# Rows, query and key weights and moments of the second stage fetched in the first stage's tail

**Profile.** One profiled execution on the slowest core, in us unless ns is written; L12 is line 12 of the kernel. 1 busy time (PEld: TensorE's weight loads), 2 busy tenths in 40 slices (PEclk: granted clock), 3 DMA queues, 4 the chain that ended last, 5 costly groups with the idle time before them and its releaser, 6 DMA issues. The chain is left out here.

```text
span 1622.3 us, 25885 instructions
## 1 busy us (share of the span) xinstructions
PE 1475.7 (91%) x7290; PEld 1197.3 (74%) x7290; DVE 1100.0 (68%) x1723; ACT 917.6 (57%) x1590; POOL 466.5 (29%) x402
## 2 busy tenths in 40 slices
PE   4799999999999999589999999999589999999875
PEld 3677777778778777468788778888468788887664
DVE  5778888888888878266626636645367777776776
ACT  5677767777777766137226235244146666666664
POOL 0111111111111112200040041220536666666444
PEclk9899999999999999889999999999889999999998
DMA  7667666776667765241112012024159999999886
GB/s 242 236 229 229 225 224 228 227 230 232 227 224 230 232 222 192 98 153 40 40 52 71 32 39 65 26 58 172 49 169 259 273 265 267 267 267 252 261 263 201
DMA packets 102773, 294.94 MB, mean 182 GB/s; under 512 B 18498, under 2 KB 36931, under 8 KB 95554
## 3 DMA queue, kind: packets, MB, share of 16 engines
q1 hardware_dynamic: 82722, 256.24, 47.1%
q0 software_dynamic: 20000, 38.10, 11.1%
HBM read 255.94 MB, written 34.41 MB: 179 GB/s over the span
## 5 line engine op out<-in xcount | busy, mean ns | idle before, releaser
L507 DVE TENSOR_TENSOR xa_ctx_lo<-xa_raw,xa_ctx_hi 128x1024 fp32r<-128x1024 f32 x256 | 338.5, 1348 | 61.3 <-ACT xa_ctx_hi L359 60.1
L359 ACT ACTIVATE xa_ctx_hi<-xa_raw 128x1024 fp32r<-128x1024 f32 x256 | 266.1, 1060 | 142.6 <-DMA xa_raw<-ctx_cols 66.4
L2103 DVE TENSOR_TENSOR ex_w_lo<-w_raw,ex_w_hi 128x1024 fp32r<-128x1024 f32 (+1 forms) x96 | 169.8, 1774 | 74.5 <-ACT ex_w_hi L1988 73.6
L1933 POOL DMA_INDIRECT out<-ex_y,shared_near_pair x64 | 132.3, 2067 | 114.6 <-DMA out<-ex_y,shared_near_pair 57.7
L1988 ACT ACTIVATE ex_w_hi<-w_raw 128x1024 fp32r<-128x1024 f32 (+1 forms) x96 | 142.0, 1496 | 24.1 <-PEq L820 24.1
L82 PE MATMUL ex_up<-ex_w_hi,ex_xT_hi 128*128 128x512 f32 x320 | 134.1, 419 | 13.5 <-DVE ex_w_lo L2103 10.5
L309 POOL TENSOR_TENSOR xa_var_eps<-xa_mean_var,xa_eps_pow 128x1 f32<-128x1 f32 x16 | 3.0, 190 | 471.5 <-DVE xa_mean_var L526 471.5
L84 PE MATMUL ex_up<-ex_w_hi,ex_xT_lo 128*128 128x512 f32 x320 | 127.2, 397 | 0.0
L83 PE MATMUL ex_up<-ex_w_lo,ex_xT_hi 128*128 128x512 f32 x320 | 126.2, 394 | 0.0
L82 PE MATMUL xa_scores<-xa_ctx_hi,xa_cw_hi 128*128 128x512 f32 x256 | 102.9, 402 | 7.3 <-DVE xa_cw_lo L507 7.3
L82 PE MATMUL xa_summed<-xa_ctx_hi,xa_probsT_hi 128*128 128x512 f32 x256 | 107.1, 418 | 0.3
(11 more groups left out here) (317 smaller groups left out, 3813.6 us busy)
## 6 DMA issues: line engine op xcount, KB each, us to landing
w_raw<-W_expert SPq DMA_DIRECT2D x50, 1536.0 KB, 9.6
xa_raw<-ctx_cols SPq DMA_DIRECT2D x128, 512.0 KB, 4.6
xa_raw<-ctx_rows SPq DMA_DIRECT2D x128, 512.0 KB, 4.5
out<-sa_acc SPq DMA_DIRECT2D x18, 256.0 KB, 2.0
xa_x_in<-x SPq DMA_DIRECT2D x16, 256.0 KB, 5.5
xa_raw<-W_lT SPq DMA_DIRECT2D x8, 512.0 KB, 4.6
x_rows<-xa_x SPq DMA_DIRECT2D x16, 256.0 KB, 5.0
normed_rows<-sa_xn_second SPq DMA_DIRECT2D x16, 256.0 KB, 2.0
```

The costliest lines, as they stand in the source:

```text
L359: return nc.scalar.activation(out, src, ACT.Copy)
L507: return V.tensor_tensor(out, raw, hi.bitcast(F32), ALU.subtract)
L1933: pool.indirect_dma_start(out, bass.IndirectOffsetOnAxis(ap=pairs, axis=0), y[:, u, :], None, compute_op=ALU.add).then_inc(added, 16)
L2103: return V.tensor_tensor(out, raw, hi.bitcast(F32), ALU.subtract)
```

**Old kernel.**

| what | value |
|---|---|
| time, median of 3 runs | 1623.21 us (1621.58 to 1625.29) |
| profiled execution's own time | 1624.14 us |
| its span | 1622.3 us |
| PE busy | 1475.7 us (91%) |
| DVE busy | 1100.0 us (68%) |
| ACT busy | 917.6 us (57%) |
| POOL busy | 466.5 us (29%) |
| mean granted TensorE clock | 0.971 |

**Reference program.**

```python
x = x + xattn(layernorm(x), ctx, ...)      # ctx: 16 x 2048 x 512
# c = layernorm(x), q = ctx
s = (c @ w_c + b_c)[:, :, None] + (q @ w_q + b_q)[:, None, :] + einsum('bcd,bqd,d->bcq', c, q, w_cq) + b_cq
c2q = softmax(s, 2) @ q
q2c = softmax(max(s, 2), 1) @ c
z = concat([c, c2q, c * c2q, c * q2c]) @ W_l.T + b_l

x = x + self_attention(layernorm(x), Wq, Wk, Wv)   # 16 heads of 32
x = x + moe(layernorm(x), ...)   # 32 experts, top 4, plus a shared expert; silu(x @ w1) * (x @ w3) @ w2
```

**Change tried.** The first stage now gets `shared` and W_qk. In its tail SyncE loads both halves of W_qk and the first group's rows, VectorE takes the moments of those rows ahead of its last addition, and GpSimd takes the inverse spread. In the second stage these steps are gone, the identity matrix is the first stage's, W_g goes to the place behind the first group's turned rows, and the first two clears of `spread` come after the low parts of the first group. Tiles of the first stage are declared in another order, so that the shared tiles lie on `raw` and `probs`.

```diff
 # first stage
-        ident = m.sb("ident", [P, P])
+        ident = shared.ident
@@ SyncE
             step(B - 2, 0, 1)
+            sp.wait_ge(lo_done.sem, lo_done.value(B - 1, 2 * NU))
+            sp.nop(nofuse=True)
+            for n in range(2):
+                sp.dma_start(shared.xg[:, n * G:(n + 1) * G, :].rearrange("p r d -> p (r d)"),
+                             W_qkT[:, n * KH:(n + 1) * KH, :].rearrange("p k n -> p (k n)")).then_inc(shared.w_landed[n], 16)
+            sp.wait_ge(probs_turned.sem, probs_turned.value(B - 1, QC))
+            sp.wait_ge(x1_stored.sem, x1_stored.value(G - 1, 16))
+            sp.nop(nofuse=True)
+            sp.dma_start(shared.x_group[:], x1_out[0:G].rearrange("b p d -> p b d")).then_inc(shared.group_landed.sem, 16)
             step(B - 1, 1, 0)
@@ GpSimd, behind step(B - 1)
+            moments, spread = shared.group_moments, shared.group_rstd
+            pool.wait_ge(moments.sem, moments.value(0, 2 * G))
+            pool.nop(nofuse=True)
+            nc.gpsimd.tensor_tensor(shared.first_var_eps[:], shared.first_mean_var[:, :, 1], eps_pow[:, 0:1].to_broadcast([P, G]), ALU.add).then_inc(spread.sem, 1)
+            pool.wait_ge(spread.sem, spread.value(0, 1))
+            pool.nop(nofuse=True)
+            nc.gpsimd.tensor_tensor(shared.first_rstd[:], shared.first_var_eps[:], eps_pow[:, 1:2].to_broadcast([P, G]), ALU.pow).then_inc(spread.sem, 1)
@@ VectorE
+            def group_moments():
+                moments = shared.group_moments
+                dve.wait_ge(shared.group_landed.sem, shared.group_landed.value(0, 16))
+                for j in range(G):
+                    V.bn_stats(shared.first_stats[:, j, :], shared.x_group[:, j, :]).then_inc(moments.sem, 1)
+                dve.wait_ge(moments.sem, moments.value(0, G))
+                dve.nop(nofuse=True)
+                for j in range(G):
+                    V.bn_aggr(shared.first_mean_var[:, j, :], shared.first_stats[:, j, :]).then_inc(moments.sem, 1)
...
                     rows_low(b + 1, NU - 3)
+                else:
+                    group_moments()
                 result(b)
 # second stage
-        stage = [probs[:].rearrange("p h n -> p (h n)"), probsT[:].rearrange("p h n -> p (h n)")]
+        stage = [shared.xg[:, n * G:(n + 1) * G, :].rearrange("p r d -> p (r d)") for n in range(2)]
@@ SyncE
-            sp.dma_start(x[:], x1_in[0:G].rearrange("b p d -> p b d")).then_inc(x_landed.sem, 16)
-            for dst, src in ((ident[:], ident_in), (before[:], before_in), (wg_raw[:], W_g)):
+            for dst, src in ((wg_raw[:], W_g), (before[:], before_in)):
                 sp.dma_start(dst, src).then_inc(const_landed, 16)
             def load_weights(n):
-                if n >= 2:
-                    sp.wait_ge(w_lo, n)
+                sp.wait_ge(w_lo, n - 1 if n < 4 else n)
                 sp.dma_start(stage[n % 2], pieces[n][0]).then_inc(w_landed[n % 2], 16)
-            load_weights(0)
-            load_weights(1)
+            load_weights(2)
+            load_weights(3)
             sp.wait_ge(setup, 1)
...
-            for n in range(2, NW):
+            for n in range(4, NW):
                 load_weights(n)
+            sp.wait_ge(setup, 2)
@@ GpSimd
-            for t in spread[0]:
-                nc.gpsimd.memset(t[:].bitcast(F32), 0.0)
...
-            first_inverse_spread(0)
+            pool.wait_ge(xnT_lo_done.sem, xnT_lo_done.value(0, G))
+            pool.nop(nofuse=True)
+            nc.gpsimd.memset(spread[0][0][:].bitcast(F32), 0.0)
+            nc.gpsimd.memset(spread[0][1][:].bitcast(F32), 0.0).then_inc(setup, 1)
             zero_spread(0)
@@ ScalarE
-            act.wait_ge(const_landed, 16 * 3)
-            copy(flat(wg[0][:]), flat(wg_raw[:])).then_inc(w_hi, 1)
...
             normed_high(0, 3)
+            act.wait_ge(const_landed, 16 * 2)
+            copy(flat(wg[0][:]), flat(wg_raw[:])).then_inc(w_hi, 1)
@@ VectorE
-            group_moments(0)
-            dve.wait_ge(w_hi, 1)
-            low(flat(wg[1][:]), flat(wg_raw[:]), flat(wg[0][:])).then_inc(w_lo, 1)
             first_norm(0, 0)
             first_norm(0, 1)
             weight_low(0)
...
             normed_low(0, 3)
-            dve.wait_ge(const_landed, 16 * 3)
+            dve.wait_ge(w_hi, 3)
+            low(flat(wg[1][:]), flat(wg_raw[:]), flat(wg[0][:])).then_inc(w_lo, 1)
+            dve.wait_ge(const_landed, 16 * 2)
             dve.wait_ge(setup, 1)
@@ TensorE
-                pe.wait_ge(w_lo, 3)
+                pe.wait_ge(w_lo, 2)
...
-            pe.wait_ge(const_landed, 16 * 3)
-            pe.wait_ge(setup, 1)
             for n in range(G):
                 turn_normed(0, n)
+            pe.wait_ge(const_landed, 16 * 2)
+            pe.wait_ge(setup, 1)
```

More of the change, by code:

```diff
@@ L84, in product, with cross_attention @@
     return nc.tensor.matmul(out, sl, mh, start=False, stop=last)
-def cross_attention(nc, x, ctx_rows, ctx_cols, w_cq, w_c, w_q, b_cq, b_c, b_q, W_lT, b_l, ident_in, x1_out):
+H = 16
+HD = D // H
+E = 32
+TOPK = 4
+CAP = 1024
+G = 4
+NG = B // G
+HE = 256
+KH = HE // P
+W13 = KD * 2 * HE
+W2 = KH * D
+TOKENS = B * P
+ROWS_OUT = TOKENS + 2 * P
+KEPT = 2 * P
+STATIC = 2 * E
+FAR = E * KEPT
+FAR_EACH = CAP - KEPT
+NONE = FAR + E * FAR_EACH
+SLOTS = NONE + P
+DROPPED = 2 * NONE
+RING = 4
+ROWS = 2 * RING
+EARLY = 2
+FAR_ROWS = 2 * ROWS
+NBLOCKS = 64
+TURNS = NBLOCKS // FAR_ROWS
+@dataclass
+class Shared:
+    expert_count: object
+    ident: object
+    before: object
+    near_pair: object
+    w_raw: object
+    xg: object
+    x_group: object
+    first_stats: object
+    first_mean_var: object
+    first_var_eps: object
+    first_rstd: object
+    group_landed: object
+    group_moments: object
+    group_rstd: object
+    w_landed: list
+    near_landed: object
+    weights_landed: list
+    gathered: list
+def cross_attention(nc, x, ctx_rows, ctx_cols, w_cq, w_c, w_q, b_cq, b_c, b_q, W_lT, b_l, ident_in, x1_out, shared, W_qkT):
     QC = CTX // BANK
@@ L103, in cross_attention @@
         wl_hi = m.sb("wl_hi", [P, KZ, D], F32R)
-        wl_lo = m.sb("wl_lo", [P, KZ, D], F32R)
-        ident = m.sb("ident", [P, P])
-        ones = m.sb("ones", [P, P])
+        x_in = m.sb("x_in", [P, 2, D])
         w_c_rows = m.sb("w_c_rows", [P, D])
         b_l_rows = m.sb("b_l_rows", [P, D])
+        probsT_hi = m.sb("probsT_hi", [P, 2, BANK], F32R)
+        probsT_lo = m.sb("probsT_lo", [P, 2, BANK], F32R)
+        raw = m.sb("raw", [P, RAW, UNIT])
+        probs = m.sb("probs", [P, CTX])
+        wl_lo = m.sb("wl_lo", [P, KZ, D], F32R)
+        ident = shared.ident
+        ones = m.sb("ones", [P, P])
         w_cq_col = m.sb("w_cq_col", [P, KD])
@@ L112, in cross_attention @@
         bias_sum = m.sb("bias_sum", [P, 1])
-        raw = m.sb("raw", [P, RAW, UNIT])
         ctx_hi = m.sb("ctx_hi", [P, RING, 2, D], F32R)
         ctx_lo = m.sb("ctx_lo", [P, RING, 2, D], F32R)
-        x_in = m.sb("x_in", [P, 2, D])
         x_bias = m.sb("x_bias", [P, D])
@@ L136, in cross_attention @@
         neg_max = m.sb("neg_max", [P, 1])
-        probs = m.sb("probs", [P, CTX])
         chunk_sum = m.sb("chunk_sum", [P, QC])
@@ L145, in cross_attention @@
         q2c = m.sb("q2c", [P, KD])
-        probsT_hi = m.sb("probsT_hi", [P, 2, BANK], F32R)
-        probsT_lo = m.sb("probsT_lo", [P, 2, BANK], F32R)
         cq2c = m.sb("cq2c", [P, D])
@@ L776, in _ @@
             step(B - 1, False)
[L779 to L811, removed]
 def self_attention_and_routing(nc, x1_in, W_qkT, W_vT, W_g, W_s13, W_s2, ident_in, before_in, normed_out, acc_out,
@@ L827, in self_attention_and_routing @@
         probsT = m.sb("probsT", [P, H, P])
+        m.sb("place_of_x_group", [P, G, D])
+        x = shared.x_group
         ident, before, expert_count = shared.ident, shared.before, shared.expert_count
@@ L848, in self_attention_and_routing @@
         eps_pow = m.sb("eps_pow", [P, 2])
-        x = m.sb("x", [P, G, D])
         xn_second = m.sb("xn_second", [P, 2, D])
@@ L852, in self_attention_and_routing @@
         xnT_lo = m.sb("xnT_lo", [P, KD, G * P], F32R)
[L853 to L856, removed]
+        stats, mean_var, var_eps, rstd = shared.first_stats, shared.first_mean_var, shared.first_var_eps, shared.first_rstd
         q_hi, q_lo = xnT_hi, xnT_lo
@@ L904, in self_attention_and_routing @@
         NW = 6
-        w_landed = [m.sem("w_landed0"), m.sem("w_landed1")]
+        w_landed = shared.w_landed
         w_hi = m.sem("w_hi")
         w_lo = m.sem("w_lo")
-        x_landed = m.tally("x_landed", 16)
+        x_landed = shared.group_landed
         x_moved = m.tally("x_moved", G, 1)
-        first_moments = m.tally("first_moments", 2 * G)
-        first_rstd = m.tally("first_rstd", 2)
+        first_moments = shared.group_moments
+        first_rstd = shared.group_rstd
         first_normed = m.tally("first_normed", G)
@@ L1350, in weight_low @@
                 _, (hi, lo), ks = pieces[n]
```

(20 more changed lines are left out.)

**Predicted.** It took a chain through VectorE (rows' landing, moments, spread, first norm, then 8.16 us of norms and splits) to bound the second stage's start; TensorE starting at 687.7 instead of 699.71 saves 12.0 us, giving 1611.2 us, range 1607 to 1616.

**Effect.** Run time stayed within half a per cent, down by 0.48%.

| | before | changed |
|---|---|---|
| time, median of 10 runs each | 1626.66 us (1620.85 to 1632.83) | 1617.76 us (1615.15 to 1621.17) |
| ratio, 95% interval | | 0.9952 [0.9936, 0.9967] |
| profiled execution: its time, its span | 1624.14, 1622.3 us | 1615.92, 1614.1 us |
| PE busy | 1475.7 us | 1478.9 us |
| POOL busy | 466.5 us | 472.8 us |

The kernel became faster: 8.9 us by the medians, 7.8 by the ratio (0.0048 x 1626.66). The kernel before has a higher median here than in its first three runs (1623.21 us). The same three lines of the slices, changed kernel: PE in the seventeenth slice is at 6, where it was at 5.

What follows compares the result with a forecast made beforehand.

Steps and rivals of the forecast that it cites:

- the head: Start of the second stage: TensorE's first projection starts at 687.7 us rather than 699.71, 12.0 us less.
- The moments fit into VectorE's idle time in the tail: First stage's tail: VectorE idled 6.71 us before its last addition, enough for the moments; the first stage should not end later.
- VectorE's chain from the first norm's end to the last low parts of the turned rows stays at 8.16 us: Second stage's start: norms and splits on VectorE stay at 8.16 us, from 679.5 to 687.7, where TensorE starts.
- The first norm was held by GpSimd's clears: Second stage's start: the 3.74 us norm waits for GpSimd's clears; without about 3.5 us of them it ends near 679.5.
- The remaining weights keep their distance behind the second half of W_qk, so I expect no new wait in the projections, and everything behind moves up whole: Second stage's projections: later weight loads cause no new wait, so the whole 12.0 us is kept behind them.
- the sum: Whole kernel: 12.0 us less from TensorE's earlier start in the second stage, giving 1611.2 us.
- The way to the slower side that it named: Second stage: clears slow VectorE's weight splits; late buffers and waits give back 12 us and 4 more, 1627 us; slower: 0.02.

**Why the prediction was right about the head and wrong about what follows.**

It forecast a gain of 12.0 us, to 1611.2 us (range 1607 to 1616), with a chance of 0.94 for faster. Measured are 1617.76 against 1626.66 us, ratio 0.9952 [0.9936, 0.9967]: faster by 7.8 us by the ratio, 8.9 by the medians. Of the 6.6 us by which 1617.76 misses 1611.2, 3.5 are the base (the kernel before had 1623.21 in its first three runs, 1626.66 over ten), and 3.1 are a gain that was forecast too large. Either alone would have left the time inside the range.

The main cause of the gain is that the first group's rows are loaded, and their moments and spread taken, in the first stage's tail. With these three alone put back, the first projection stood 22.5 us behind the first stage's last addition (13.7 changed, 25.6 before), and the kernel took as long as before: ratio 1.0007 [0.9987, 1.0028]. The early load of the query and key weights W_qk is needed beside it: with that alone put back the projection stood 18.7 us behind.

Point by point:

- The moments fit into VectorE's idle time in the tail: right. They took 2.8 us, and 2.28 us of VectorE's idle time were left before the last addition.
- VectorE's chain from the first norm's end to the last low parts of the turned rows stays at 8.16 us, and TensorE follows it; first projection 13.6 us behind the addition (687.7 less 674.09): right. The first norm ended 5.4 us behind the addition, as forecast, the chain took 8.2 us, and the projection came at 13.72 us in both traces of the changed kernel, so 11.9 us were saved there.
- The first norm was held by GpSimd's clears: right. It ended 0.28 us behind a clear of GpSimd before; with only the clears put back into the setup the first two norms took 3.99 us instead of 1.81, and the projection came 2.2 us later. The Trainium skill, "SBUF — State Buffer", section "Who interferes with whom", has VectorE and GpSimd share one pair of ports under an exclusive lock, which a tensor_scalar (the norm is one) can contend for in its two-port mode; the trace agrees that the norm is held (3.99 against 1.81 us). The moved clears then ran beside weight splits without slowing them: 2.29 us each, before and after.
- "The remaining weights keep their distance behind the second half of W_qk, so I expect no new wait in the projections, and everything behind moves up whole": this is the step that failed; the sum put nothing for it. The loads kept their distance only up to the first load of shared weights (issued 1.3 us ahead of the projection, before and after). The three loads of shared weights took 5.9, 7.2 and 6.9 us instead of 5.1, 5.0 and 4.8. VectorE's last weight split, the low part of the last piece, waits for the last load, which is issued when the first one's split is done, so it ended 20.0 us behind the first projection instead of 17.1. TensorE waited 4.76 us for the copies of values behind it (0.72 before). After that wait its granted clock stood at 0.5 until about 712 us, 1.5 us more. From the first projection to the first store of normed rows 4.4 us came back: 2.9 of the split, 1.5 of the clock; in a second trace it was 3.6.
- The cause of the longer loads is shown in part: the writes of zeros (1.28 MB, padding rows and empty tables) now run among them. Before, they went out while TensorE waited for the first norm. The change put two weight loads ahead of them in SyncE's program, and the second waits for VectorE's low part of W_qk, so the writes left 6 us after GpSimd's setup was over. The order does this, not the early start: with the rows' load, moments and spread put back they left 15.4 us after the setup, and the loads took 5.8, 7.3 and 6.2 us. With the four large writes (1 MB) moved into the first stage's tail the loads took 5.5, 5.3 and 5.0 us, the split ended at 17.7 us, and the stretch from the last addition to the first store took 68.25 us instead of 71.73 and 70.91. In all five traces with the writes in place the first load took 5.8 to 6.1 us and the middle one 6.8 to 7.4; with the large ones moved away 5.3 to 5.5 and 5.2 to 5.3. The Trainium skill, "DMA: Bandwidth & Descriptors", section "Queues, rings and completion order", has each DMA engine take one queue's descriptors in ring order; by that a load issued behind the writes waits for their share of each engine, and the trace agrees (7.2 us against 5.3 for the middle load).
- What stays open is the last load, which makes up 2.1 of the split's 2.9 us. With the same writes in place it took 6.9, 5.9, 6.2, 4.8 and 4.8 us in five traces, so that the writes lengthen it is not shown; in the 6.9 us one, 2 us were a trickle of at most 55 GB/s behind the bulk. Why the first load is slow with the writes issued just behind it is open too.
- The way to the slower side that it named had stage buffers free late and waits for the values, but put it down to weight splits slowed by the clears. The wait came, the cause did not: no split was slowed, and with the clears beside them two loads took 5.3 and 5.2 us once the large writes were away.

Shown in the stretch, not in the whole time: moving the large writes saved 2.7 to 3.5 us up to the first store, but the kernel's ratio stayed at 0.9949 [0.9928, 0.9970]. Its trace still has 411.1 us from the last addition to the fourth group's first store, against 411.9 and 414.1 in the changed kernel; falls of the granted clock in later groups, 1.3 us each and different from trace to trace of one kernel, are as large as what is sought. Putting all writes ahead of the loads of W_v and the shared weights did not help either (ratio 0.9964 [0.9945, 0.9984], loads 6.2, 5.1 and 6.2 us, W_v itself 6.4 instead of 4.8): there W_v paid, and two weight loads overlapped.

**What to carry to other kernels.**

When a chain at a stage's head is taken out, list what used to run unseen beside it, here 1.28 MB of setup writes, and ask what it will stand beside afterwards. Then read the issuing engine's program in order: a load that waits for a buffer holds back every transfer written behind it, whether or not they share anything. A distance between two issues carries over only as long as the transfer and the step between them take the same time, and the duration of a transfer does not carry over by itself. Before a slow transfer is blamed, follow which one the next step waits for: here the slowest of three loads delayed nothing. Give work that nobody waits for soon (padding, clears) a place in the stretch where the queue is idle, and measure such a change between marks inside the trace: stage lengths with no change of code wander by more than the effect.

**What the runs showed of the hardware that was not expected.**

- Two parts of a change that each moved the first projection were worth much less at the end of the stretch: W_qk put back cost 5.0 us at the projection and 1.5 to 2.3 at the first store, the clears put back 2.2 and 0.2 to 1.0.
- Whether TensorE's clock falls behind a short wait is not fixed by the wait's length: after a wait of 2.36 us it stayed up (33.7 us from the wait's end to the store), after 2.37 and 2.45 us it fell (34.8 and 34.9 us), after 0.72 and 1.37 us it stayed up (33.35 us both times). At one place, 21 us behind the first group's first store, with the same code and waits of 0.33 to 0.34 and 0.60 us, the granted clock was 1.00 in one trace of the changed kernel and 0.50 for 3 us in the other; to the next group's first store it took 113.5 against 114.9 us.
- The first stage's last addition lay anywhere from 671.0 to 676.4 us in nine traces. Among the seven traces with the moments ahead of it, the four in which the granted clock fell to 0.5 in the last products had it some 1.5 us later against the stage's own tail: VectorE's idle time before the addition was 3.8 us in these and 2.28 in the other three.
